# A wait on landed gathers, three times a part, in the edge-attention stage of a graph kernel

## Chip, core and metric

One Trainium2 chip, one of its cores. The metric is the device time of one execution in microseconds (us), taken as the median of repeated executions that are not profiled.

## What is computed

The reference is a two-layer graph network over 3125 nodes (256 features) and 100,000 edges that are sorted by target. The change lies in the second layer's relational attention. Each edge takes a row of a table by (source node, relation), adds a score of its target, and the messages of all edges of a target are summed under a softmax:

```python
h_all = jnp.einsum('nf,rof->rno', x, W).reshape(r, n, h, d)
h_src = h_all[edge_type, src]
scores = jnp.einsum('ehd,hd->eh', h_src, attn_src) + jnp.einsum('ehd,hd->eh', h_dst, attn_dst)
scores = jnp.where(scores > 0, scores, NEG_SLOPE * scores)
amax = jnp.maximum(jax.ops.segment_max(scores, dst, num_segments=n), 0.0)
w = jnp.exp(scores - amax[dst])
denom = jax.ops.segment_sum(w, dst, num_segments=n) + 1e-12
out = jax.ops.segment_sum(h_src * (w / denom[dst])[..., None], dst, num_segments=n)
```

All else (the first layer, the linear attention, two mixtures of experts) lies before or after this stage and isn't touched.

## The kernel before

The table (`relation_rows`, one row of 264 floats for each node and relation: 256 features and 8 head scores) is written to DRAM by `mixing_tables`. The 784 chunks of 128 edges are worked through in 28 parts of 28 chunks (`PART`). For each chunk POOL issues one indirect DMA, a gather of 128 table rows, into the slot of its part (`RowGather.fetch`, L2470). There are three slots (`RING`), used in turn; by the tiles that they share memory with, the rows call them `relations_or_ring` (parts 0, 3, 6, ...), `tables_or_ring` (1, 4, ...) and `xn_or_ring` (2, 5, ...). Each slot has one semaphore, `landed[k]`, to which each gather adds 16 when its rows are in place.

The first 40 gathers (all of part 0, 12 of part 1) are issued beside the stage before (`mix_rows`). The rest are issued by the POOL program of `attend`, which does nothing else. From part 3 on it waits, ahead of every fourth gather of a part, until PE has used the same group of four chunks of the part that held the slot before:

```python
for n in range(ahead, NC):
    p, j = n // PART, n % PART
    if j % MGRP == 0 and p >= RING:
        pl.wait_ge(used, (p - RING) * MG + j // MGRP + 1)
    gather.fetch(n)
```

In `attend` the other engines run one loop over the parts, in orders written out by hand:

- DVE, for part n: the maxima of runs of equal targets, forward and backward (scans L2751, L2759; between the runs L2765 to L2770), the scores below the greatest (`below_greatest`, L2782 to L2785), the weighting of the gathered rows (`weigh`, seven instructions of L2801), then for part n+1 the targets' own scores (`own_scores`, L2712 to L2726) and `scores` (L2736, L2739). `scores` is where DVE waits for `landed`: all 28 gathers of its part. Between these stand one-hot matrices (L2810, L2708).
- PE: transposes for the scans, `own_scores` of the part after next (L2610), and `messages` of this part (L2647, seven groups of four chunks; the last matmul of a group counts up `used`). In one turn of the loop the order is messages 0 to 4 with own scores 0 to 2 between them, then own scores 3 to 6 in one go, then messages 5 and 6, then the carry (L2652, L2657).
- ACT: the exponentials (L2577, L2579) and the copy of the sum (L2588). SP: each part's targets and scores in, its sum out.

`own_sum` is counted up by PE after own scores 6; DVE's `own_scores` waits for it ahead of L2720.

Of the kernel before, what the change touches and what calls it, by code (L numbers as in the profile page):

```python
# [51 lines left out]
PART = 28  # L52
NPART = NC // PART
RING = 3
# [3 lines left out]
MGRP = 4  # L58
# [2416 lines left out]
def attend(g, name, c, near_rows, targets, sums, gaps, gather, ahead, oh, masked):  # L2475
# [8 lines left out]
    with ExitStack() as ctx:  # L2484
# [29 lines left out]
        landed = gather.landed  # L2514
# [16 lines left out]
        with nc.Block() as block:  # L2531
            @block.gpsimd
            def _(pl):
                for n in range(ahead, NC):
                    p, j = n // PART, n % PART
                    if j % MGRP == 0 and p >= RING:
                        pl.wait_ge(used, (p - RING) * MG + j // MGRP + 1)
                    gather.fetch(n)

            @block.sync  # L2540
            def _(sp):
# [55 lines left out]
            def _(pe):  # L2597
# [62 lines left out]
                def nothing(*_):  # L2660
                    pass
# [641 lines left out]
def build_program(nc, io, out):  # L3303
# [12 lines left out]
    with ExitStack() as ctx:  # L3316
# [115 lines left out]
        with ExitStack() as edges:  # L3432
            tables_or_ring = g.sb(edges, "tables_or_ring1", [P, slot])
            gaps = RunGaps(g, edges, c, targets, gaps_dram)
            ring = [t[:, 0:slot].rearrange("p (j d) -> p j d", d=RW)
                    for t in (relations_or_ring, tables_or_ring, rows_or_ring)]
            gather = RowGather(g, c, table, ring)
            ahead = 40
            with ExitStack() as own:
                context = g.ps(own, "context", [P, KT, MMN])  # L3440
                mixing_tables(g, "tab", c, c.xn, wt, wkv, gain, shift, table, dst_rows, gaps, tables_or_ring, context)
                mix_rows(g, "mix1", c, c.xn, context, wq, wo, fold, bo, gather, ahead)
            oh = mixing_or_onehot[:, 0:PART * P].rearrange("p (j n) -> p j n", n=P)
            masked = relations_or_ring[:, slot:slot + PART // 2 * R * HD].rearrange("p (j n) -> p j n", n=R * HD)
            attend(g, "att", c, dst_rows, targets, sums, gaps, gather, ahead, oh, masked)
# [121 lines left out]
```

## Time and profile before

| What | us |
|---|---|
| median of 3 executions, not profiled | 3804.57 (3804.05 to 3808.92) |
| span of the profiled execution, first to last instruction | 4098.0 |
| of it, attention: first to last gather of `attend` | 2468.34 to 3617.6 |

For the profiled execution the record gives its span alone; its whole time isn't listed. The span alone is 293.4 us above the median. Mean granted TensorE clock in it 0.844. Busy share of its span: PE 76%, weight loads 57%, DVE 50%, POOL 28%, ACT 19%. Matmul ends in the records are modelled; a gather's record is POOL's own work for it, not the transfer.

In the rows, a timeline line is: start us, duration us, engine, line, operation, out<-in, count, and in brackets the idle time of the engine before it with what ended it ("issue": nothing that the profile shows; "remote": a semaphore whose cause isn't resolved).

### The profile page before, as it was taken

Reading aid. Unit: us, or ns where it says so; the run is one execution under the profiler, and the core shown is the slowest. Engines: PE = TensorE matmul, PEld = TensorE weight load, DVE = VectorE, ACT = ScalarE, POOL = GpSimd, SP = SyncE. Lnnn points to the kernel's source line nnn. Section 1 sums busy time; section 2 is a strip of 40 time slices with the busy share of each in tenths; the row PEclk is TensorE's granted clock in tenths of the full one; section 3 lists DMA queues with packets and bytes.
Section 4 is the critical chain, followed back from the end, with each engine's and each line's share of the span. In section 5 each row is a group of like instructions: output and inputs, shape, how many; then the busy total and the mean of one; then the engine's idle time right before and its main releaser. Section 6 shows DMA issues by size and latency. Waiting matters only on the chain. (4 is left out here: it accounts for less than half of the span.)

```text
span 4098.0 us, 47338 instructions
## 1 busy us (share of the span) xinstructions
PE 3118.7 (76%) x13799; PEld 2350.2 (57%) x13800; DVE 2064.2 (50%) x5095; ACT 772.4 (19%) x1562; POOL 1143.2 (28%) x1204
## 2 busy tenths in 40 slices
PE   3899979979989645999939954667667676776596
PEld 2577768868877533888825533545445454553384
DVE  7999923323334450000056634666666666665144
ACT  0122212222222331233303310000000000003131
POOL 3700000000000024000040034666666666620304
PEclk8999989989999756999969975777767677776798
DMA  2722255534420014122133223344344443413123
GB/s 77 286 96 96 96 135 129 129 104 130 130 82 0 1 50 130 59 69 77 56 78 127 116 90 98 108 112 120 106 113 119 113 123 113 123 36 100 59 84 98
DMA packets 321692, 406.51 MB, mean 99 GB/s; under 512 B 42535, under 2 KB 261521, under 8 KB 318129
## 3 DMA queue, kind: packets, MB, share of 16 engines
q1 hardware_dynamic: 249536, 227.87, 17.8%
q0 software_dynamic: 55792, 159.24, 13.8%
q10 hardware_dynamic: 16256, 18.10, 1.4%
q8 instruction: 51, 0.84, 0.1%
q14 instruction: 57, 0.46, 0.0%
HBM read 282.57 MB, written 122.54 MB: 99 GB/s over the span
## 5 line engine op out<-in xcount | busy, mean ns | idle before, releaser
L496 PE MATMUL counts_acc<-onehot_lo,onehot_key 128*128 128x400 bf16 x2000 | 363.9, 338 | 48.8 <-DVE onehot_key L478 48.7
L2470 POOL DMA_INDIRECT relations_or_ring<-relation_rows,table_row x280 | 278.7, 995 | 426.9 <-SPq L2244 258.2
L475 DVE TENSOR_SCALAR onehot_lo<-node_ids,source_lo 128x800 bf16<-128x800 int16 x1000 | 357.9, 432 | 0.0
L496 PEld LDWEIGHTS counts_acc<-onehot_lo,onehot_key 128*128 128x128 bf16 x2000 | 268.4, 139 | 148.3 <-DVE onehot_key L478 88.1
L2610 PE MATMUL att_po<-att_near,att_onehotT 128*128 128x64 f32 x1568 | 242.4, 307 | 90.3 <-issue 83.2
L607 PE MATMUL agg_agg<-xn_or_ring,agg_slab 128*128 128x257 f32 x1250 | 278.8, 382 | 26.2 <-DMA agg_slab<-edge_counts 26.2
L607 PE MATMUL agg_agg<-x_gnn,agg_slab 128*128 128x257 f32 x1250 | 277.2, 381 | 19.5 <-DMA agg_slab<-edge_counts 19.5
L2470 POOL DMA_INDIRECT tables_or_ring<-relation_rows,table_row x252 | 249.0, 988 | 148.2 <-issue 72.9
L2470 POOL DMA_INDIRECT xn_or_ring<-relation_rows,table_row x252 | 251.1, 996 | 133.8 <-issue 71.7
L2610 PEld LDWEIGHTS att_po<-att_near,att_onehotT 128*128 128x128 f32 x1568 | 225.4, 222 | 99.8 <-issue 98.8
L607 PEld LDWEIGHTS agg_agg<-xn_or_ring,agg_slab 128*128 128x128 f32 x1250 | 238.7, 191 | 62.1 <-DMA agg_slab<-edge_counts 26.2
L607 PEld LDWEIGHTS agg_agg<-x_gnn,agg_slab 128*128 128x128 f32 x1250 | 237.6, 190 | 55.6 <-DMA agg_slab<-edge_counts 20.2
L2647 PE MATMUL att_acc<-relations_or_ring,mixing_or_onehot 128*128 128x264 f32 x560 | 189.6, 480 | 73.3 <-issue 69.8
L1238 DVE TENSOR_SCALAR ffn_xe<-ffn_pt,xn_or_ring 128x256 f32<-128x256 f32 x60 | 29.9, 540 | 421.0 <-PE ffn_pt L1199 421.0
L2647 PE MATMUL att_acc<-xn_or_ring,mixing_or_onehot 128*128 128x264 f32 x504 | 171.1, 479 | 70.5 <-issue 68.2
L1213 PE MATMUL ffn_ph<-ffn_xe,wide_w 128*128 128x256 f32 x960 | 216.0, 383 | 8.4 <-ACT ffn_h L1255 7.0
L1222 PE MATMUL ffn_py<-wide_w,ffn_h 128*128 128x256 f32 x960 | 215.5, 383 | 4.9 <-ACT ffn_h L1255 4.9
L2647 PE MATMUL att_acc<-tables_or_ring,mixing_or_onehot 128*128 128x264 f32 x504 | 166.2, 471 | 51.4 <-issue 48.6
L1213 PEld LDWEIGHTS ffn_ph<-ffn_xe,wide_w 128*128 128x128 f32 x960 | 183.4, 192 | 36.3 <-ACT ffn_h L1255 9.4
L731 POOL TENSOR_TENSOR x_residual<-x_residual,agg_z 128x256 f32 (+1 forms) x25 | 18.1, 724 | 661.8 <-issue 386.2
L1222 PEld LDWEIGHTS ffn_py<-wide_w,ffn_h 128*128 128x128 f32 x960 | 180.7, 191 | 34.1 <-issue 10.5
L641 DVE TENSOR_SCALAR agg_inv<-agg_agg 128x1 f32<-128x1 f32 x50 | 7.9, 158 | 378.8 <-PE agg_agg L607 378.8
(507 smaller groups left out, 5127.4 us busy)
## 6 DMA issues: line engine op xcount, KB each, us to landing
agg_slab<-edge_counts SPq DMA_DIRECT2D x50, 1600.0 KB, 8.0
edge_counts<-counts_out SPq DMA_DIRECT2D x100, 400.0 KB, 2.3
relation_rows<-tables_or_ring SPq DMA_DIRECT2D x25, 1056.0 KB, 3.9
att_targets<-targets SPq DMA_DIRECT2D x28, 896.0 KB
wide_w<-L_ffn_W ACTq DMA_DIRECT2D x14, 1024.0 KB, 7.1
expert_rows_in<-blank_rows POOLq DMA_DIRECT2D x34, 256.0 KB
expert_rows_out<-blank_rows POOLq DMA_DIRECT2D x33, 256.0 KB
ffn_xin<-expert_rows_in SPq DMA_DIRECT2D x31, 256.0 KB
```

What stands on the lines that cost most here:

```text
L475: nc.vector.tensor_scalar(oh_lo[:, k, j, :], c.nodes[:, 0:LO], lo[:, ds(at + j, 1)], None, ALU.is_equal)
L496: mm = nc.tensor.matmul(acc[:, k, h, 0:HALF_LO], oh_key[:, k, :, j], oh_lo[:, k, j, h * HALF_LO:(h + 1) * HALF_LO], start=False, stop=Fals ...
L607: mm = nc.tensor.matmul(pa[:, b, 0:D + 1], slab[:, b, k * P:(k + 1) * P], xn[:, k, 0:D + 1], start=(k == 0), stop=(k == NT - 1))
L641: link(nc.vector.tensor_scalar(inv[:, b, 0:1], pa[:, b, D:D + 1], 1.0, None, ALU.max))
L731: nc.gpsimd.tensor_tensor(tile_of(add_to, t), tile_of(add_to, t), z[:, b, :], ALU.add).then_inc(added, 1)
L1213: mm = nc.tensor.matmul(ph[:, m % 4, 0:UNIT], w1s[:, b, k, m * P:(m + 1) * P], xe[:, k, :], start=(k == 0), stop=(k == KT - 1))
L1222: mm = nc.tensor.matmul(py[:, s, 0:D], h[:, m, s * P:(s + 1) * P], w2s[:, b, m, :], start=(m == 0), stop=(m == mt - 1))
L1238: ins = nc.vector.tensor_scalar(xe[:, k, :], pt[:, k * UNIT:(k + 1) * UNIT], ln[0][:, k, ds(e, 1)], ln[1][:, k, ds(e, 1)], ALU.mult, ALU.add)
L2470: self.nc.gpsimd.indirect_dma_start(self.slots[p % RING][:, j, :], None, self.rows_of, bass.IndirectOffsetOnAxis(ap=self.c.row[:, n:n + 1] ...
L2610: mm = nc.tensor.matmul(po[:, j // bank, j % bank * sc:(j % bank + 1) * sc], ohT[:, j * P:(j + 1) * P], near[:, p % 2, :], start=True, sto ...
L2647: mm = nc.tensor.matmul(acc[:, 0:RW], oh[:, j, :], slots(p)[:, j, :], start=j == 0, stop=False)
```

## The change

After each gather whose index in its part is 7, 15 or 23, POOL waits until the slot's semaphore shows all gathers issued so far for that part (and for the parts that held the slot before). Nothing else changes. The loop begins with gather 40, which has index 12 in part 1.

```diff
                     gather.fetch(n)
+                    if j % (2 * MGRP) == 2 * MGRP - 1:
+                        pl.wait_ge(landed[p % RING], 16 * (p // RING * PART + j + 1))
```

(`MGRP` is 4, `PART` 28, `RING` 3.)

## Rows read from the trace of the kernel before

**Rows 1.** Busy time by engine, 2600 to 3600 us, with count of instructions.

```profile
core 0: us, PE busy (x) PEld busy (x) DVE busy (x) ACT busy (x) POOL busy (x), PEclk, DMA share, GB/s
2600.00:3600.00 1000.00, 693.93 (x2950) 511.51 (x2948) 653.42 (x1063) 50.36 (x164) 658.18 (x663) 0.73 0.41 116
```

**Rows 2.** Waits, 2600 to 3600 us: us in total, times, longest.

```profile
PEld att_acc L2647 <- issue: 244.7, 188, 3.2
PE att_acc L2647 <- issue: 179.0, 139, 3.0
DVE att_greatest L2782 <- remote: 148.5, 23, 12.6
DVE relations_or_ring L2720 <- remote: 99.4, 18, 7.2
POOL tables_or_ring L2470 <- issue: 64.7, 207, 1.9
POOL xn_or_ring L2470 <- issue: 63.1, 207, 0.3
POOL xn_or_ring L2470 <- PE att_acc L2647: 56.3, 15, 7.1
POOL relations_or_ring L2470 <- issue: 60.6, 199, 0.3
...
POOL relations_or_ring L2470 <- PE att_acc L2647: 38.5, 13, 6.8
POOL tables_or_ring L2470 <- PE att_acc L2647: 34.8, 14, 4.2
```

**Rows 3.** Timeline, POOL, 2380 to 2560 us and 3570 to 3640 us.

```profile
2468.34 0.94 POOL L2470 DMA_INDIRECT tables_or_ring<-relation_rows,table_row  x1 [30.63 <-POOLq L2244]
...
2557.65 0.94 POOL L2470 DMA_INDIRECT relations_or_ring<-relation_rows,table_row  x1 [32.12 <-PE att_acc L2647]
...
3616.18 1.43 POOL L2470 DMA_INDIRECT relations_or_ring<-relation_rows,table_row  x1 [0.30 <-issue]
```

**Rows 4.** Timeline, one turn of the loop, 2960 to 3030 us, all engines.

```profile
2961.15 3.70 PE L2610 MATMUL att_po<-att_near,att_onehotT 128*128 128x64 f32 x32
...
2975.65 0.95 POOL L2470 DMA_INDIRECT relations_or_ring<-relation_rows,table_row  x1 [0.30 <-issue]
2975.92 0.60 PE L2647 MATMUL att_acc<-relations_or_ring,mixing_or_onehot 128*128 128x264 f32 x1 [1.53 <-issue]
2978.04 1.30 PE L2647 MATMUL att_acc<-relations_or_ring,mixing_or_onehot 128*128 128x264 f32 x2 [1.53 <-issue]
2980.14 3.24 PE L2647 MATMUL att_acc<-relations_or_ring,mixing_or_onehot 128*128 128x264 f32 x7 [0.80 <-issue]
2980.41 1.28 DVE L2720 TENSOR_TENSOR relations_or_ring<-att_po,att_of_type 128x448 f32<-128x448 f32 x2 [7.21 <-remote]
2980.67 0.94 POOL L2470 DMA_INDIRECT relations_or_ring<-relation_rows,table_row  x1 [4.07 <-DMA xn_or_ring<-L_ffn_ln_b_t]
...
2985.29 0.54 DVE L2736 TENSOR_TENSOR att_scores<-xn_or_ring,att_own 128x224 f32<-128x224 f32 x1
...
2990.06 1.43 POOL L2470 DMA_INDIRECT relations_or_ring<-relation_rows,table_row  x1 [0.30 <-issue]
...
2997.50 1.96 PE L2647 MATMUL att_acc<-tables_or_ring,mixing_or_onehot 128*128 128x264 f32 x8
...
3026.53 0.54 DVE L2736 TENSOR_TENSOR att_scores<-relations_or_ring,att_own 128x224 f32<-128x224 f32 x1
```

**Rows 5.** Timeline, 2058 to 2135 us: another stage's gathers and DVE waiting for them.

```profile
2071.99 0.95 POOL L1094 DMA_INDIRECT coll_got<-expert_rows_out,slots  x1 [0.30 <-issue]
...
2074.80 1.00 DVE L1123 SCALAR_TENSOR_TENSOR x_residual<-coll_got,shares,x_residual 128x256 f32<-128x256 f32 x2 [1.10 <-DMA coll_got<-expert_rows_out,slots]
```

## Prediction

> **What bounds the kernel now.** I read the change's stage alone, parts 3 to 27 of the attention, in five views: busy time by engine, waits, POOL's timeline, one turn of the loop on all engines, and another place where gathers are waited for.
>
> POOL first. In 1000 us it issues 663 gathers and is busy 658.18 us, 0.993 us each [rows 1]. Between gathers it is idle for "issue" 64.7 + 63.1 + 60.6 = 188.4 us in 613 cases, 0.307 us each [rows 2]. So a gather costs the stream 1.30 us and a part of 28 of them 28 x 1.30 = 36.4 us when nothing holds POOL up. The stretch holds 663 / 28 = 23.7 parts, 42.2 us each; the first gather of part 3 to the end of the last one of part 27 gives the same, (3617.6 - 2557.65) / 25 = 42.4 us [rows 3]. In this execution POOL is thus idle for some 6 us a part, and the waits say why: it waits for PE to use a slot, 56.3 + 38.5 + 34.8 = 129.6 us [rows 2], 5.5 a part, the rest behind misnamed releasers such as the 4.07 us in one turn [rows 4].
>
> Nor are the rows late for DVE. The last gather of a `relations_or_ring` part ends at 2991.49 and DVE reads its scores at 3026.53, 35 us later [rows 4], 33 if some 2 us pass until the rows are in place. So in the profiled execution the gathers don't set the pace; DVE and PE do, in a loop of 3026.53 - 2985.29 = 41.2 us or a little more.
>
> **But the profiled execution is not the timed one.** Its span, 4098.0 us, is 293.4 us above the median of 3804.57, and the record gives nothing else of its time. The reader should ask where that sits. In the loop PE shows a stretch that its work doesn't explain: own scores 3 to 6, 32 passes, are recorded in 3.70 us from 2961.15; yet DVE, which waits only for them, starts at 2980.41 after 7.21 us of "remote", and meanwhile PE's message passes come with 1.53 us of idle time for "issue" between them, where eight such passes take 1.96 us elsewhere [rows 4]. It repeats: PE is idle for "issue" 179.0 us, its weight loads 244.7, and DVE waits "remote" 148.5 + 99.4 = 247.9 us [rows 2], 247.9 / 23.7 = 10.5 us a part. That is of the size of the 293.4 us (27 parts would make 282). I take it, as an inference, that most of this is in the profiled execution alone. Without it the loop of DVE and PE needs 42.3 - 10.5 = 31.8 us at the least, less than POOL's 36.4. Then in the timed runs **POOL's stream of gathers is the bound**, and it has no idle time left to hide a wait.
>
> **The change, part by part.** Nothing is removed or moved; no instruction of another engine and no DMA is added.
>
> *How many waits.* Three a part: from gather 40 on, two in part 1, three in part 2, 25 x 3 = 75 in parts 3 to 27. The five in parts 1 and 2 cost nothing: POOL is idle 32.12 us behind them, until part 0 is used [rows 3]; the cover would have to fall below 5 x 1.85 = 9 us to let them through.
>
> *What is queued behind a wait.* On POOL only the next gathers. Who waits for those is DVE's `scores`, at the 28th of a part. SP, ACT and PE wait for no gather by themselves.
>
> *Price of one.* No row of this stage shows POOL waiting for a gather. The nearest: in an earlier stage a gather of the same kind starts at 2071.99, ends at 2072.94, and DVE, idle for 1.10 us for just that transfer, starts at 2074.80, 1.86 us after the end [rows 5]. Today the next gather starts 0.30 us after the end. If that 0.30 runs beside the wait, a wait costs 1.86 - 0.30 = 1.55 us; if the next gather spends it after the wait, 1.85 us. Nothing makes it a gain on POOL itself, since POOL can't start earlier than today. I take the middle, 1.7.
>
> The Trainium skill, page "DMA: Bandwidth & Descriptors", section "Anatomy of one DMA — SWDGE (gpsimd) path", puts a fixed cost of about 2.0 us, most of it the confirmation of the last write, on each such transfer, plus bytes over 436 GB/s. For 135 KB that is an estimate of 2.3 us; if it all followed the gather's record, less 0.3, the sum would be 75 x 2.0 = 150 us. The row of 1.86 us is somewhat below it and decides.
>
> *Sum, timed runs.* POOL's part becomes 36.4 + 3 x 1.7 = 41.5 us. With POOL the bound before and after, the 33 us by which the gathers were ahead are spent in both, and the end moves by 75 x 1.7 = 127.5 us: 3804.6 + 127.5 = **3932**. With the two ends of the price, 3921 and 3943.
>
> *Sum, profiled execution.* There the same 5.1 us a part fit into the 6 us of idle time: its span would stay within some 10 us of 4098.0. I forecast the timed runs.
>
> **Rivals.**
>
> *1. It is hidden (no change).* If the loop of DVE and PE takes 41 us or more in timed runs too, the waits only take the place of those for `used`. Point of decision: a loop of L us loses 25 x (41.5 - L) less the 33 us that the gathers are ahead, nothing from L = 40.2 up. For it: the rows as they stand show no late gather and 6 us of idle time. Against: the 293.4 us have to sit somewhere, and no other stretch has such "remote" waits. Time 3804.6.
>
> *2. Partly hidden.* L between 36.4 and 40.2. At 38, 25 x 3.5 - 33 = 54 us: 3859.
>
> *3. Faster.* The slow stretch of PE is real and comes from the gathers: PE's idle for "issue" ends at 2980.14, 3.5 us after the last gather of a burst ended at 2976.60 [rows 4]. A wait after the 16th gather would then fall into each stretch and end it 1.7 us sooner, DVE's 7.21 us would shrink, and with them the loop: 25 x 1.7 = 42 us, 3762. It decides only if the loop, not POOL, is the bound. Against: as many gathers run as before, so the same burden comes back later in the turn.
>
> *4. Dearer.* The landing takes longer beside SP's loads of targets, or by the page's figure: 75 x 2.1 = 158 us, 3962.
>
> The skill's same page, section "Rules for kernel authors", advises to issue early and wait late, so that the fixed cost overlaps; the change does the opposite. Rows here show no such wait to compare.
>
> **Numbers.** A measurement of this kernel tells about 0.2% (7.6 us) from no change. The forecast (POOL the bound in timed runs) gets 0.55, partly hidden 0.20, hidden 0.16, faster 0.05, dearer 0.04. So slower 0.79, same 0.16, faster 0.05. The range goes from the hidden case, 3802, to 3960: it takes in forecast, partly and most of hidden, and leaves out faster and dearer, some 0.1. The likeliest case's own range is 3921 to 3943.
>
> **What would show it.** Right: after each eighth gather POOL idles about 2.0 us (0.30 before), the waits for `used` shrink to nearly nothing, and a part takes POOL 41 to 42 us. DVE's `scores`, today never held up, waits for `landed` in the timed runs, but the profiled span may hardly grow; then only the times show the cost, and a kernel without PE's slow stretch would have to show why. Wrong: equal times, with POOL still waiting for `used` (rival 1); a shorter "remote" wait of DVE and a shorter time (rival 3); idle times of 3 us after the new waits (rival 4).

## The result, and the profile after

The change makes the kernel slower. After it, the median is 3976.91 us (3975.82 to 3978.01, 4 runs); before it, measured beside it, 3806.57 us (3804.05 to 3808.92, 4 runs). The ratio is 1.0444, 95% interval 1.0431 to 1.0458. That is 170 us more; the forecast was 127.5 us more, 3932, with 3960 as the upper end. The direction and the bound came out as forecast. The price of a wait and the number of waits that are paid did not.

The profiled execution after the change took 3976.4 us, with a span of 3974.7. The profile of before that the prediction read was a disturbed execution. The unchanged kernel, profiled again (`e1_before_again`, below), has a span of 3806.4 us and took 3808.04. Times of before are taken from that one here.

The view of waits, after, 2500 to 3500 us: engine, line, what it waited for, us in total, times, longest.

```profile
DVE att_scores L2738 <- DMA tables_or_ring<-relation_rows,table_row: 74.2, 8, 10.3
DVE att_scores L2738 <- DMA relations_or_ring<-relation_rows,table_row: 69.3, 7, 10.4
DVE att_scores L2738 <- DMA xn_or_ring<-relation_rows,table_row: 67.8, 7, 10.4
...
POOL relations_or_ring L2470 <- DMA relations_or_ring<-relation_rows,table_row: 60.6, 24, 3.3
POOL relations_or_ring L2470 <- issue: 60.3, 198, 0.3
...
POOL tables_or_ring L2470 <- DMA tables_or_ring<-relation_rows,table_row: 56.7, 24, 3.2
POOL xn_or_ring L2470 <- issue: 56.1, 184, 0.3
POOL xn_or_ring L2470 <- DMA xn_or_ring<-relation_rows,table_row: 55.1, 22, 3.2
...
POOL xn_or_ring L2470 <- PE att_acc L2649: 0.3, 1, 0.3
```

This answers to [rows 2]. The waits of POOL for PE, 129.6 us there, are one of 0.3 us; but most of them belonged to that execution, as `e1_before_again` has 6.0 us of them in all. What the change adds is POOL's wait for its own gathers, 60.6 + 56.7 + 55.1 = 172.4 us in 70 cases, 2.46 us each. DVE now waits for rows at the head of every part, 211.3 us in 22 cases, 9.6 us each, where `e1_before_again` has 62.5 us in 18 cases. (Lines of `attend` stand two lower in this kernel: `scores` is L2738, `messages` L2649.)

Over the whole execution the gathers' own view gives all of these waits, after:

```profile
  DMA relations_or_ring<-relation_rows,table_row: 66.9, 27
  DMA xn_or_ring<-relation_rows,table_row: 66.1, 27
  DMA tables_or_ring<-relation_rows,table_row: 60.9, 26
...
DMA to landing us min/median/max: 2.7/2.8/5.4
```

They are 27 + 27 + 26 = 80 waits, 193.9 us, 2.42 us each. Ahead of a gather that waits for nothing POOL idles 0.30 us; above that a wait costs 2.12 us, and 80 of them 170 us. That is the whole of the measured difference. The last line says why a wait isn't shorter: a gather's rows are in place 2.7 us after its start at the least and 2.8 us at the median, where its own record takes 0.95.

The timeline shows one part, after (start us, duration us, engine, line, operation, out<-in, count, idle time before):

```profile
2898.37 0.94 POOL L2470 DMA_INDIRECT relations_or_ring<-relation_rows,table_row  x1 [2.67 <-DMA relations_or_ring<-relation_rows,table_row]
...
2907.30 0.95 POOL L2470 DMA_INDIRECT relations_or_ring<-relation_rows,table_row  x1 [0.30 <-issue]
2910.59 0.94 POOL L2470 DMA_INDIRECT relations_or_ring<-relation_rows,table_row  x1 [2.33 <-DMA relations_or_ring<-relation_rows,table_row]
...
2922.31 0.94 POOL L2470 DMA_INDIRECT relations_or_ring<-relation_rows,table_row  x1 [2.03 <-DMA relations_or_ring<-relation_rows,table_row]
...
2928.90 0.54 DVE L2738 TENSOR_TENSOR att_scores<-relations_or_ring,att_own 128x224 f32<-128x224 f32 x1 [10.16 <-DMA relations_or_ring<-relation_rows,table_row]
...
2934.31 0.33 SPq L2549 DMA_DIRECT2D att_targets<-targets  x1
...
2940.82 0.94 POOL L2470 DMA_INDIRECT tables_or_ring<-relation_rows,table_row  x1 [2.67 <-DMA tables_or_ring<-relation_rows,table_row]
```

Three gathers of the part start late, by 2.67, 2.33 and 2.03 us instead of 0.30, and DVE, which needs all 28, then stands for 10.16 us. The first of each three follows a load that SP issued some 6 us before (L2549, the targets of a later part; 5.2 us to landing at the median). Averaged over parts 3 to 27, the idle time is 2.76 us after gather 7, 2.45 after gather 15 and 2.10 after gather 23.

From the first gather of part 3 to the end of the last one of part 27 it is 1070.6 us after and 913.5 us before (`e1_before_again`): 42.8 and 36.5 us a part. Nearly all of the 168.3 us between the spans lies ahead of the last gather, which starts at 3566.6 after and at 3398.9 before, 167.7 us apart.

### The profile page after: what moved, and what is told of

It reads as the page before. It is cut to its first block and busy times, and to the rows that moved or that the text cites. A ratio compares the mean times of both kernels' runs of the same rounds, so it can differ in the third digit from the quotient of the medians.

```text
span 3974.7 us, 47413 instructions
## 1 busy us (share of the span) xinstructions
PE 2992.0 (75%) x13799; PEld 2302.9 (58%) x13800; DVE 2063.5 (52%) x5095; ACT 773.1 (19%) x1562; POOL 1146.1 (29%) x1204
## 5 line engine op out<-in xcount | busy, mean ns | idle before, releaser
L2620 PE MATMUL att_pseq<-ident,att_scores 128*112 128x128 f32 x56 | 18.9, 441 | 383.6 <-DVE att_scores L2741 383.6
L2612 PE MATMUL att_po<-att_near,att_onehotT 128*128 128x64 f32 x1568 | 229.1, 307 | 27.9 <-issue 21.9
L2612 PEld LDWEIGHTS att_po<-att_near,att_onehotT 128*128 128x128 f32 x1568 | 215.9, 220 | 39.3 <-issue 38.5
L2106 PE MATMUL tab_po<-relations_or_ring,tables_or_ring 128*128 128x512 f32 (+1 forms) x500 | 186.9, 529 | 0.0
```

Source lines behind the costliest of these rows:

```text
L2106: mm = nc.tensor.matmul(po[:, at % depth, 0:w], stT[:, t % 2, k, :], wt[:, k, n * MMN:n * MMN + w], start=(k == 0), stop=(k == KT - 1))
L2612: mm = nc.tensor.matmul(po[:, j // bank, j % bank * sc:(j % bank + 1) * sc], ohT[:, j * P:(j + 1) * P], near[:, p % 2, :], start=True, sto ...
L2620: mm = nc.tensor.transpose(pseq[0:PH, k * P:(k + 1) * P], st[:, p % 2, k, :, :].rearrange("p h r -> p (h r)"), c.ident)
```

## The experiments

### The unchanged kernel again

Theory: in timed executions POOL's stream of gathers is the bound. Rival: the loop of DVE and PE is, as that profile showed.

> The kernel before, unchanged, for a second profile. Theory (POOL's stream of gathers is the bound, the first profile was disturbed): span about 3805 us, no waits of POOL for used, DVE's scores waiting some 4 us a part for the landing, a part every 36.4 us. Rival (the loop of DVE and PE is the bound, as the first profile shows): span about 4098 us or, if shorter, still POOL waiting some 5 us a part for PE.

The time is 3811.49 us against 3811.11, ratio 1.0001 (0.999 to 1.0011). Waits of `e1_before_again`, 2400 to 3400 us:

```profile
POOL relations_or_ring L2470 <- issue: 76.5, 251, 0.3
POOL tables_or_ring L2470 <- issue: 75.2, 247, 0.3
POOL xn_or_ring L2470 <- issue: 74.6, 245, 0.3
...
DVE att_scores L2736 <- DMA tables_or_ring<-relation_rows,table_row: 22.5, 6, 4.4
...
DVE att_scores L2736 <- DMA xn_or_ring<-relation_rows,table_row: 20.8, 6, 4.1
...
DVE att_scores L2736 <- DMA relations_or_ring<-relation_rows,table_row: 19.2, 6, 4.4
```

PE's waits for "issue" in `messages` (179.0 and 244.7 us) and DVE's for "remote" (247.9 us) of [rows 2] are gone but for 4.6 us, as is the 32.12 us stop of [rows 3]; POOL's wait for PE is 6.0 us in 19 cases over the whole execution. DVE waits for gathers, 62.5 us here. Its timeline, at the heads of two parts in a row:

```profile
2926.44 0.54 DVE L2736 TENSOR_TENSOR att_scores<-xn_or_ring,att_own 128x224 f32<-128x224 f32 x1 [3.15 <-DMA xn_or_ring<-relation_rows,table_row]
...
2963.09 0.53 DVE L2736 TENSOR_TENSOR att_scores<-relations_or_ring,att_own 128x224 f32<-128x224 f32 x1 [4.44 <-DMA relations_or_ring<-relation_rows,table_row]
```

They are 36.65 us apart; POOL's stream takes 36.5 us a part on average. In the first nine parts `scores` doesn't wait and comes about every 33 us: there DVE and PE work off the gathers that were issued ahead, and their own loop sets their pace. POOL's stream runs without a stop all the while, and it sets the end.

### Is POOL the bound: less work on DVE, fewer gathers

First, DVE weights 8 of the 256 features of each row, and the kernel leaves the rest unweighted:

```diff
-                        rows = slots(p)[:, group(q), 0:D].rearrange("p n (h d) -> p n h d", h=HD)
-                        nc.vector.tensor_tensor(rows, rows, spread_inner(weight[:, group(q), :], D // HD),
-                                                ALU.mult).then_inc(msg_ready, 1)
+                        rows = slots(p)[:, group(q), 0:HD]
+                        nc.vector.tensor_tensor(rows, rows, weight[:, group(q), :], ALU.mult).then_inc(msg_ready, 1)
```

> The kernel before with DVE's weighting cut to 8 of 256 features of a row (it leaves the weighting of the rest out), 7 us a part less on DVE. Theory (gathers are the bound): the time stays within 0.3% of 3806.6. Rival (the loop of DVE and PE is the bound): shorter by 25 x 5 to 7 us, 3630 to 3680.

3794.87 us against 3811.11, ratio 0.9954 (0.9937 to 0.997), a little more than the 0.3% allowed for. The stream of gathers is as long as before (1027.2 us from first to last against 1025.7 in `e1_before_again`); behind the last gather it is 392 us to the end instead of 406. Seven of these 14 us lie in the last part, whose weighting has no gather beside it; the other seven lie in the stages after it, and their cause stays open. Up to the last gather, what DVE saves it waits. The gathers' view of `e1_before_again` and of `e2_light_weigh`, who waited for them (us, times):

```profile
  DVE att_scores L2736: 67.3, 19
```

```profile
  DVE att_scores L2736: 240.2, 24
```

Second, four gathers a part fewer, from part 3 on (the kernel leaves out the rows of every seventh chunk):

```diff
                         pl.wait_ge(used, (p - RING) * MG + j // MGRP + 1)
+                    if p >= RING and j % 7 == 6:
+                        continue
                     gather.fetch(n)
...
-                    v.wait_ge(landed[p % RING], 16 * PART * (p // RING + 1))
+                    v.wait_ge(landed[p % RING], 16 * (PART + 24 * (p // RING)))
```

> The kernel before with 24 instead of 28 gathers in each of parts 3 to 27 (it leaves out the rows of every seventh chunk). Theory: 24 x 1.30 = 31.2 us a part for POOL, the loop of some 32 us takes over: 25 x (36.4 - 32) = 110 us shorter, 3697; at most 100 x 1.30 = 130 us, 3677. Rival (gathers are not the bound): 3806.

3741.06 us, ratio 0.9812 (0.9796 to 0.9829), 70 us less, where 110 were expected. Waits of `e3_24_gathers`, 2600 to 3300 us:

```profile
POOL xn_or_ring L2470 <- PE att_acc L2649: 12.2, 7, 2.1
POOL tables_or_ring L2470 <- PE att_acc L2649: 11.1, 7, 1.6
POOL relations_or_ring L2470 <- PE att_acc L2649: 9.2, 7, 1.3
```

With a stream of 24 x 1.30 = 31.2 us POOL waits for PE again, and `scores` comes every 32.2 to 33.6 us without a wait: the loop of DVE and PE needs 33.0 us, and takes over there. So the bound is POOL at 36.4 us, with the other loop 3.4 us behind it. The expectation let all 25 parts gain. But the first nine come every 33 us in `e1_before_again` too; only the other 18 get shorter, by 3.6 us each, 65 us.

### Is it the wait itself, or what it waits for

```diff
+                    if j % (2 * MGRP) == 2 * MGRP - 1:
+                        pl.wait_ge(landed[(p - 1) % RING], 16 * PART * ((p - 1) // RING + 1))
```

> The three waits stay at their places, but each waits for the gathers of the part before, which have long landed. Theory (the cost is the landing of the newest gather): no change, 3806.6 within 0.3%. Rival (a wait between gathers costs by itself, by the stop of POOL's queue): 80 waits x 0.5 to 2 us, 3846 to 3966.

3810.35 us, ratio 0.9996 (0.9987 to 1.0006). As many waits at the same places, for rows that landed long before, cost nothing. The price is the landing of the gather just issued.

### The price of one wait

More waits (after every fourth gather, 186 in all) and fewer (after gather 23 alone, 27 in all):

```diff
-                    if j % (2 * MGRP) == 2 * MGRP - 1:
+                    if j % MGRP == MGRP - 1:
```

> The change at every fourth gather: 186 waits in place of 80. Theory (nothing is hidden, each wait holds the stream up by 2.1 us more than the 0.30 us of before): 186 x 2.1 = 391 us over before, about 4200 us. Rival (a share of the cost is fixed, or the landing is shorter with fewer gathers in flight): 300 us or less over before.

4188.1 us, ratio 1.0997 (1.0975 to 1.1019): 379.5 us, 2.04 each.

```diff
-                    if j % (2 * MGRP) == 2 * MGRP - 1:
+                    if j == 23:
```

> The change with the wait after gather 23 of a part alone: 27 waits. Theory: each as long as there with all three, 2.10 - 0.30 = 1.80 us, 27 x 1.80 = 49 us over before. Rival (some slack hides a single wait a part): 0 to 20 us over before.

3859.66 us, ratio 1.0136 (1.0119 to 1.0153): 51 us, 1.9 each. The gathers' view of `e6_one_wait_at_23`:

```profile
  DMA xn_or_ring<-relation_rows,table_row: 19.8, 9
  DMA relations_or_ring<-relation_rows,table_row: 19.2, 9
  DMA tables_or_ring<-relation_rows,table_row: 18.8, 9
```

57.8 us in 27 waits are 2.14 us each, 1.84 above the 0.30 that any gather has; the same place in the changed kernel has 2.10, 1.80 above. That is the price where little else is transferred beside it. In `e5_every_fourth` the idle time is 2.08 to 2.2 us on average at every place but after gather 3, where it is 4.06 and SP's load of targets has just been issued. So SP's load was tried next.

### Waits without SP's load beside them, waits from part 3 on

Targets loaded for part 0 alone, on top of the change (the kernel leaves out the other loads, and the later parts compare with part 0's targets):

```diff
-                    sp.dma_start(tb, targets[1 + p * PE_LEN:1 + (p + 1) * PE_LEN].rearrange("(a n) -> a n", a=1)
-                                 .to_broadcast([P, PE_LEN])).then_inc(tb_in, 16)
+                    if p == 0:
+                        sp.dma_start(tb, targets[1 + p * PE_LEN:1 + (p + 1) * PE_LEN].rearrange("(a n) -> a n", a=1)
+                                     .to_broadcast([P, PE_LEN])).then_inc(tb_in, 16)
...
-                        v.wait_ge(tb_in, 16 * (p + 1))
+                        v.wait_ge(tb_in, 16)
```

> The changed kernel without SP's loads of the targets of parts 1 to 27 (it leaves them out and uses part 0's targets). Theory (the wait after gather 7 is longer than the others since its transfer runs beside that load): idle time after gather 7 falls from 2.8 to about 2.1 us, 26 x 0.65 = 17 us less than the changed kernel, about 3960 us. Rival (it is longer for another reason): idle time stays 2.8 us, time within 4 us of the changed kernel.

3961.52 us, ratio 1.0406 (1.0389 to 1.0424), 15 us less than with the change whole. The mean idle time after gather 7 falls from 2.76 to 2.10 us, after gather 23 it stays at 2.10; after gather 15 it is 2.62, no shorter than before (parts 3 to 27). POOL's timeline in `e7_after_no_target_loads` (after gathers 7, 15 and 23 of one part):

```profile
2891.01 1.10 POOL L2470 DMA_INDIRECT relations_or_ring<-relation_rows,table_row  x1 [2.07 <-DMA relations_or_ring<-relation_rows,table_row]
...
2904.84 0.94 POOL L2470 DMA_INDIRECT relations_or_ring<-relation_rows,table_row  x1 [4.00 <-DMA relations_or_ring<-relation_rows,table_row]
...
2916.64 0.94 POOL L2470 DMA_INDIRECT relations_or_ring<-relation_rows,table_row  x1 [2.12 <-DMA relations_or_ring<-relation_rows,table_row]
```

SP issued nothing in the 9 us before the 4.00. The DMA packets of the trace show something else beside the rows of gather 15: a packet of the kind that the profile calls `instruction` (queue q8, 16 KB), here 0.93 us long and 2.65 us after the gather's start. The changed kernel's trace has the same pattern. In 10 of its 25 parts such a packet (or one of 8 KB on q14) is still under way 1.7 us after the start of gather 15, and the idle time is 2.33 to 3.29 us, 2.88 on average. In 14 parts none is, and it is 2.02 to 2.12, 2.08 on average. In the one part left, SP's loads run beside it, and it is 3.29. `weigh` runs beside long and short ones alike. No run takes these packets away, so the trace shows that the two go together and not that one causes the other.

The change without the five waits of parts 1 and 2:

```diff
-                    if j % (2 * MGRP) == 2 * MGRP - 1:
+                    if j % (2 * MGRP) == 2 * MGRP - 1 and p >= RING:
```

> The change without its five waits in parts 1 and 2. Theory (no idle time of POOL covers them): 5 x 2.1 = 10 us less than the changed kernel, about 3966 us, 75 x 2.1 = 158 us over before. Rival (they are covered, as the prediction had it): within 3 us of the changed kernel.

3965.68 us, ratio 1.0411 (1.0393 to 1.0428), 11 us less than with all 80. The times of this kernel spread over 11 us themselves, but the profiles agree with the difference: the first gather of part 3 starts at 2485.9 us in `e8_waits_from_part_3`, at 2486.4 in `e1_before_again` and at 2496.9 after the whole change. The five are not free; they cost about what the others do.

### A faster stream of gathers

If POOL's stream is the bound, a shorter gather should shorten the kernel. In `e1_before_again` a gather takes 0.94 us at the shortest and 1.00 on average, since some last longer beside certain DVE instructions: one that starts at 2893.97 takes 1.43, and the one-hot of the targets (L2708) runs from 2894.13 to 2895.28 beside it. First that instruction was written in another form:

```diff
-                    nc.vector.tensor_scalar(ohT[:, part], tb[:, part], lane_a[:, 0:1], None, ALU.is_equal
-                                            ).then_inc(ohT_ready, 1)
+                    nc.vector.tensor_tensor(ohT[:, part], tb[:, part], lane_a[:, 0:1].to_broadcast([P, half * P]),
+                                            ALU.is_equal).then_inc(ohT_ready, 1)
```

> The kernel before with DVE's comparison of line 2708 written as a tensor-tensor comparison against the lane numbers spread along the row (same result). Theory (POOL's stream is the bound, and two gathers a part take 1.4 to 1.7 us in place of 0.95 beside that instruction, while gathers beside the tensor-tensor comparison of line 2810 take 0.95): up to 25 x 1.1 = 28 us less than before, about 3780 us, although DVE's own instruction gets longer than 1.15 us. Rival (gathers are not the bound, or the form does not matter): 3808 us or more.

A miss: 3835.47 us against 3807.74, ratio 1.0074 (1.006 to 1.0088). The timeline of `e9_onehot_by_tensor`:

```profile
2910.54 2.02 DVE L2708 TENSOR_TENSOR att_onehotT<-att_targets,att_lane 128x1792 f32<-128x1792 int16 x1
...
2911.08 2.30 POOL L2470 DMA_INDIRECT xn_or_ring<-relation_rows,table_row  x1 [0.30 <-issue]
```

The instruction takes 2.02 us instead of 1.15, and the gather beside it is held until after its end. So the length of one instruction might be what counts, not its form. The same comparison in pieces, two (and then four) for each half:

```diff
-                    nc.vector.tensor_scalar(ohT[:, part], tb[:, part], lane_a[:, 0:1], None, ALU.is_equal
-                                            ).then_inc(ohT_ready, 1)
+                    mid = k * half * P + half * P // 2
+                    link(nc.vector.tensor_scalar(ohT[:, part.start:mid], tb[:, part.start:mid], lane_a[:, 0:1], None,
+                                                 ALU.is_equal))
+                    nc.vector.tensor_scalar(ohT[:, mid:part.stop], tb[:, mid:part.stop], lane_a[:, 0:1], None,
+                                            ALU.is_equal).then_inc(ohT_ready, 1)
```

> The kernel before, with the tensor-scalar comparison of targets (L2708, 1.15 us over 1792 columns, two a part) cut into two of 896 columns each, some 0.6 us each. In the kernel before, run again, a gather's mean is 1.00 us where the shortest is 0.94, which is 28 x 0.06 = 1.7 us a part, 40 us in 25 parts. Theory A: POOL's gather is held up while one such instruction lasts and goes on when it ends; beside instructions of 0.6 us no gather takes over 1.3 us, and the time falls by 10 to 30 us. Theory B: the second half follows the first at once and holds POOL as long as the whole did; gathers still take up to 1.9 us and the time is the same within 0.2%.

3790.81 us against 3809.34, ratio 0.9954 (0.994 to 0.9967). The fall of 18.5 us is as theory A has it; the longest gather, 1.41 us, is a little over its 1.3.

> As e10_onehot_in_halves, but each comparison in four pieces of 448 columns, some 0.4 us each (0.69 us for 896, 1.15 for 1792). With halves a gather's mean fell from 1.00 to 0.974 us and the time by 18.5 us; the shortest is 0.945, so 28 x 0.029 = 0.8 us a part, 20 us in 25 parts, are still lost, in part beside these comparisons, in part beside the other one-hot (L2810) and the scans. If POOL is held up while one DVE instruction lasts: mean 0.96 us, another 5 to 10 us, some 3783 against 3809. If pieces in a row hold as long as the whole: as with halves, 3791.

3779.7 us against 3807.2, ratio 0.9927 (0.9914 to 0.9941): **0.7% faster than the kernel before**, with no work left out. The groups of gathers by form, 2600 to 3400 us (count, busy us, mean ns), one slot each of `e1_before_again`, `e10_onehot_in_halves` and `e11_onehot_in_quarters`:

```profile
L2470 POOL DMA_INDIRECT tables_or_ring<-relation_rows,table_row x196 | 196.0, 1000 | 59.7 <-issue 58.5 <-PE att_acc L2647 1.2
```

```profile
L2470 POOL DMA_INDIRECT tables_or_ring<-relation_rows,table_row x196 | 190.1, 970 | 59.7 <-issue 58.2 <-PE att_acc L2647 1.5
```

```profile
L2470 POOL DMA_INDIRECT tables_or_ring<-relation_rows,table_row x196 | 188.3, 961 | 59.7 <-issue 58.8 <-PE att_acc L2647 0.9
```

In this slot and stretch the mean falls from 1.000 to 0.970 and 0.961 us. Over all 700 gathers of parts 3 to 27 it falls from 1.001 to 0.974 and 0.959, which makes 19 and 29 us, against 18.5 and 27.5 measured. In the quarters a piece takes 0.50 us and eight of them 4.0 us of DVE a part, where the two whole ones took 2.3: DVE works more, and the kernel is faster, because DVE has the time and POOL has not. Little of that time is left: with quarters `scores` comes every 34.1 us up to part 20, without a wait, and POOL's stream takes 35.4 us a part.

## Why the prediction was right, and where not

*POOL's 1.30 us a gather, 36.4 us a part:* right; POOL's stream takes 36.5 us a part in `e1_before_again`.

*"The profiled execution is not the timed one":* right. The second profile lies 2 us from its time and has none of the 247.9 us of "remote". Where the first one's came from stays open; shown is only that they do not recur. Its slow message passes were therefore no property of the kernel, and rival 3 (faster) had nothing to act on.

*A loop of DVE and PE of 31.8 us or more, so POOL is the bound:* right, 33.0 us (`e3_24_gathers`). With it rivals 1 and 2 fall, which needed 40.2 and 36.4 us or more. `e2_light_weigh`, `e10_onehot_in_halves` and `e11_onehot_in_quarters` say the same from three other sides.

*Nothing but the next gather is queued behind a wait, and the wait is paid whole:* right (`e4_wait_for_part_before`, `e6_one_wait_at_23`).

*Price of one wait, "I take the middle, 1.7":* the term that was mis-sized. Measured: 2.12 us. It has three pieces. With no load beside it the price is 1.80 to 1.84 us (after gather 23, and `e6_one_wait_at_23`), near the prediction's upper end of 1.85: the rows land as late after the gather as [rows 5] showed, and nearly all of the next gather's 0.30 us comes after the wait, not beside it. After gather 7 the price is 2.46 us, because SP's load of targets is on its way; without it 1.80 (`e7_after_no_target_loads`). After gather 15 it is 2.15; the waits there are long in the parts where an `instruction` packet runs beside the rows, which no run has tested. The price came from a row of another stage, and rival 4 named SP's loads, but as a case of 0.04 and not as a part of the price. In 25 parts this is 25 x (0.76 + 0.45 + 0.10) = 33 us.

The Trainium skill, page "DMA: Bandwidth & Descriptors", section "Anatomy of one DMA — SWDGE (gpsimd) path", led to 2.0 us as an estimate of the price. The trace puts its measured 2.12 nearer to that than to the 1.7 taken; the 1.80 to 1.84 of a wait with no load beside it lies between them.

*"The five in parts 1 and 2 cost nothing":* wrong. The 32.12 us of [rows 3] that were to cover them belong to that one profiled execution. POOL's timeline after the change, where the five are:

```profile
2436.20 0.94 POOL L2470 DMA_INDIRECT tables_or_ring<-relation_rows,table_row  x1 [2.14 <-DMA tables_or_ring<-relation_rows,table_row]
...
2447.96 0.94 POOL L2470 DMA_INDIRECT tables_or_ring<-relation_rows,table_row  x1 [2.05 <-DMA tables_or_ring<-relation_rows,table_row]
...
2467.07 0.94 POOL L2470 DMA_INDIRECT xn_or_ring<-relation_rows,table_row  x1 [2.52 <-DMA xn_or_ring<-relation_rows,table_row]
...
2478.95 0.94 POOL L2470 DMA_INDIRECT xn_or_ring<-relation_rows,table_row  x1 [2.04 <-DMA xn_or_ring<-relation_rows,table_row]
...
2491.94 0.94 POOL L2470 DMA_INDIRECT xn_or_ring<-relation_rows,table_row  x1 [2.25 <-DMA xn_or_ring<-relation_rows,table_row]
...
2508.94 0.94 POOL L2470 DMA_INDIRECT relations_or_ring<-relation_rows,table_row  x1 [2.13 <-DMA relations_or_ring<-relation_rows,table_row]
```

No stop follows them: 2508.94 is a gather of part 3, and it waits for its own part's rows. `e8_waits_from_part_3` prices the five at 11 us. The argument had declared the profiled execution's waits for PE unreal in one paragraph and used one of them as cover in the next.

*The sum:* 33 us on the price and 11 us on the five make 44, the size of the 42.5 us that were missing. The range ended at 3960, short of rival 4's 3962, and with the five paid at 2.1 us that rival comes to 3973.

## What to carry to other kernels

Before a profile is read for its bound, compare the profiled execution's span with the timed runs; where it is longer, no idle time of it may be used as cover, not even in a part of the argument that seems to stand by itself. A wait for a transfer just issued cost the waiting stream the whole landing plus the start of the next transfer (2.1 us of idle time here instead of 0.30), and more where another queue loaded at that moment (2.76); price it at the upper bound and look in the same stage for who else transfers. When POOL's stream of indirect gathers is the bound, find the DVE instructions beside which gathers get longer and try cutting those into shorter ones, as long as DVE's own loop stays shorter than the stream.

## What the runs showed that was not expected

A gather is held up by some DVE instructions for as long as one of them lasts. A comparison of 1792 columns that took 2.0 us of DVE made the kernel 28 us slower as one instruction (`e9_onehot_by_tensor`) and 27 us faster than the kernel before as four (`e11_onehot_in_quarters`). The longest gather of the whole stage was 2.54 us with the 2.02 us form, 1.89 with the 1.15 us one, 1.41 with halves of 0.69 and 1.34 with quarters. The Trainium skill, page "SBUF — State Buffer", section "Who interferes with whom", has DVE in its two-port modes and GpSimd contend for a pair of ports that whoever comes first holds for its whole instruction; the trace agrees in that the length of the single instruction decides. Whether these comparisons run in such a mode, no run here shows.

Not every DVE instruction holds a gather. During the 8.01 us of `weigh` (L2801, seven instructions from 2910.11 in `e1_before_again`) each gather takes 0.94 or 0.95 us. The other one-hot (L2810, 0.69 us) holds none either: in `e11_onehot_in_quarters` the 31 gathers that ran beside it alone took at most 0.96 us. The longest gathers left there, 1.28 to 1.34 us, ran beside the scans of earlier results (L2759, then L2751, 0.75 and 0.69 us): the 12 gathers beside these two alone took 1.26 us on average. By the kernel's code `weigh` and L2810 read one of their two inputs from PSUM, while these scans and the instruction of `e9_onehot_by_tensor` read both from SBUF. That may be what decides; no run changed the place of an input alone.
